# Opening of a sorted mixture of experts: the token copy on VectorE, register loads and fixed products moved, the router chain in four pieces, a new order of turns

### What is the reference?

```python
def _L0_ffn_ref(x, router_w, router_b, w1, b1, w2, b2):
    logits = jnp.einsum('bsd,de->bse', x, router_w) + router_b
    probs = jax.nn.softmax(logits, axis=-1)
    top1 = jnp.argmax(probs, axis=-1)
    out = jnp.zeros_like(x)
    for i in range(E):                      # E = 8, hidden 512
        h = jnp.einsum('bsd,df->bsf', x, w1[i]) + b1[i]
        a, g = jnp.split(h, 2, axis=-1)
        y = jnp.einsum('bsh,hd->bsd', a * jax.nn.sigmoid(g), w2[i]) + b2[i]
        out = out + jnp.where((top1 == i)[..., None], y, 0.0)
    return out
...
x = x + _L0_ffn_ref(_layernorm(x, axis=-1), L0_ffn_router_w, L0_ffn_router_b, L0_ffn_w1, L0_ffn_b1, L0_ffn_w2, L0_ffn_b2)
```

### What does the change do?

VectorE takes over the copy of the sorted tokens from PSUM to `Sorted.xT`, after it has written `begins`. TensorE's two products of the fixed window for block 0 stand ahead of its register loads. ScalarE reads its register and copies the first spare weights ahead of the copy of `expert_of`. The router chain on VectorE, before one step of the stream, is four. TURNS and HUMS are new for all four engines and the whole program; HUMS has 104 ones in place of 112.

```diff
@@ -187,30 +187,29 @@
-TURNS = [[0, 1, 1, 3, 1, 1, 3, 2, 2, 2, 1, 1, 1, 6, 1, 3, 3, 2, 2, 1, 1, 5, 1, 2, 1, 2, 6, 1, 1, 1, 1, 1, 1, 1, 2, 4, 2, 4, 3,
...
+TURNS = [[2, 2, 1, 2, 1, 2, 1, 1, 1, 1, 2, 2, 1, 6, 1, 1, 1, 1, 1, 1, 1, 1, 1, 1, 1, 1, 1, 5, 1, 1, 3, 2, 1, 2, 1, 1, 3, 2, 3,
...
@@ -954,9 +953,9 @@
 
         PLACED = {n: i + 1 for i, n in enumerate((
             "shares", "slot_of", "place0", "place1", "begin", "is_early", "count", "weights", "early", "latest", "overflow", "begins",
-            "y0"))}
+            "xT", "y0"))}
         DRAWN = {n: i + 1 for i, n in enumerate((
-            "picks_T", "place_bf0", "place_bf1", "xT", "expert_of", "w0", "bias0", "back", "w1", "bias1", "bias2", "w2", "w_out",
+            "picks_T", "place_bf0", "place_bf1", "w0", "expert_of", "bias0", "back", "w1", "bias1", "bias2", "w2", "w_out",
             "bias3", "w3", "yT", "y1"))}
         SORTED_PSUM = {n: i + 1 for i, n in enumerate(("picks_T", "xT", "back", "expert_of", "bias0", "bias3", "y0", "y1"))}
         NBLK = F0 // 128
@@ -976,7 +975,7 @@
 
         def windows(begins):
 
-            return [(0, slice(0, S)), (E0, bass.ds(begins[0], S))] + [(e, bass.ds(begins[e], S)) for e in range(1, E0)]
+            return [(E0, bass.ds(begins[0], S))] + [(e, bass.ds(begins[e], S)) for e in range(1, E0)]
 
         def sorted_pe(pe, at, z):
 
@@ -1032,12 +1031,8 @@
             ins.then_inc(sorted_psum, 1)
             yield
             yield from hums(z, 1, 3)
-            pe.wait_ge(placed, PLACED["begins"])
-            _, from_ = nc.values_load_multi_w_load_instructions(
-                begins[0:1, 0:E0], engines=[mybir.EngineType.PE], min_val=0, max_val=TOKENS,
-                skip_runtime_bounds_check_because="they are counts of the 256 tokens, made on the chip from one-hot rows")
             gates_ps, values_ps, out_ps = z.bank[0], z.bank[1], streams[1].bank[2]
-            first, *others = windows(from_)
+            first = (0, slice(0, S))
 
             def window_pe(dst, part, b, window):
                 e, at_ = window
@@ -1045,22 +1040,27 @@
                 if e == E0 - 1:
                     ins.then_inc(z.sem["f_psum"], 1)
 
+            pe.wait_ge(placed, PLACED["xT"])
+            pe.wait_ge(zero_set, 1)
+            for come in experts_in:
+                pe.wait_ge(come, 16)
+            window_pe(gates_ps, "gate", 0, first)
+            window_pe(values_ps, "value", 0, first)
+            pe.wait_ge(placed, PLACED["begins"])
+            _, from_ = nc.values_load_multi_w_load_instructions(
+                begins[0:1, 0:E0], engines=[mybir.EngineType.PE], min_val=0, max_val=TOKENS,
+                skip_runtime_bounds_check_because="they are counts of the 256 tokens, made on the chip from one-hot rows")
+            others = windows(from_)
             def bias_block_pe(b):
                 for part, at_ in (("gate", 0), ("value", TOKENS)):
                     ins = nc.tensor.matmul(bias_psum[b][:, at_:at_ + TOKENS], pair_bias(part, b), Sorted.expert_of, start=True,
                                            stop=True)
                 return ins
 
-            pe.wait_ge(drawn, DRAWN["xT"])
-            pe.wait_ge(zero_set, 1)
-            for come in experts_in:
-                pe.wait_ge(come, 16)
             for b in range(NBLK):
                 if b:
                     pe.wait_ge(biased, 2 * b - 1)
-                window_pe(gates_ps, "gate", b, first)
-                if b == 0:
-                    window_pe(values_ps, "value", b, first)
+                    window_pe(gates_ps, "gate", b, first)
                 pe.wait_ge(drawn, DRAWN["w%d" % b])
                 for n, window in enumerate(others):
                     if b == 0 and n == 4:
@@ -1139,15 +1139,13 @@
                 act.wait_ge(placed, PLACED["place%d" % i])
                 nc.scalar.copy(Sorted.place_bf[:, i, :], Sorted.place[:, i, :]).then_inc(drawn, 1)
                 yield
-            drawn_act("xT", "xT", Sorted.xT[:, 0:TOKENS], streams[1].bank[3][:, 0:TOKENS])
-            yield
-            drawn_act("expert_of", "expert_of", Sorted.expert_of, z.bank[2][0:PARTS * E0, 0:TOKENS])
-            yield
             act.wait_ge(placed, PLACED["weights"])
             for come in experts_in:
                 act.wait_ge(come, 16)
             from_ = act.value_load(begins[0:1, E0:E0 + 1], min_val=0, max_val=(E0 - 1) * X0)
             spare_act(0, 256)
+            yield
+            drawn_act("expert_of", "expert_of", Sorted.expert_of, z.bank[2][0:PARTS * E0, 0:TOKENS])
             yield
             drawn_act("bias0", "bias0", Sorted.bias[:, 0, :], bias_psum[0])
             yield
@@ -1210,12 +1211,12 @@
             nc.vector.tensor_scalar(picks[:, z.i, :].rearrange("p (k e) -> p k e", k=PARTS),
                                     r.unsqueeze(1).broadcast_to([128, PARTS, E0]), best, None,
                                     ALU.is_equal).then_inc(z.sem["r_step"], 1)
+            yield
 
         def sorted_dve(dve, at, z):
             x_stats_dve(dve, at, z)
             yield
-            picks_dve(dve, at, z)
-            yield
+            yield from picks_dve(dve, at, z)
             normed_dve(dve, at, z, z.x, z.xn)
             yield
             if z.i:
@@ -1250,6 +1251,9 @@
             done("latest")
             nc.vector.tensor_scalar(begins[:, 0:1], latest, float(S), None, ALU.add).then_inc(placed, 1)
             nc.vector.tensor_copy(begins[:, 1:E0], begin[:, 1:E0]).then_inc(placed, 1)
+            yield
+            dve.wait_ge(sorted_psum, SORTED_PSUM["xT"])
+            nc.vector.tensor_copy(Sorted.xT[:, 0:TOKENS], streams[1].bank[3][:, 0:TOKENS]).then_inc(placed, 1)
             yield
             for b in range(NBLK):
                 gate, value = z.bank[0][:, 0:TOKENS], z.bank[1][:, 0:TOKENS]
```

More of the change, by code:

```diff
@@ L187 @@
 V_BIAS = ["L0x", "L1a", "L1x", "L2a"]
-TURNS = [[0, 1, 1, 3, 1, 1, 3, 2, 2, 2, 1, 1, 1, 6, 1, 3, 3, 2, 2, 1, 1, 5, 1, 2, 1, 2, 6, 1, 1, 1, 1, 1, 1, 1, 2, 4, 2, 4, 3,
[20 rows of a table removed]
-HUMS = ['0000110000010100001101101101011110011110111111111011110011000001000011111100101001001100110000000000000000000000000000010001010010001101111000000000000010000000000000000100010100000010000100000001100000000011001001000',
-        '00000000000000110101000000011110000001001000000001101010010000000000000000000000000000000000000000000000000000000000000011000001111010000000000000000000000100000110000110000101000000100000000000001101100']
+TURNS = [[2, 2, 1, 2, 1, 2, 1, 1, 1, 1, 2, 2, 1, 6, 1, 1, 1, 1, 1, 1, 1, 1, 1, 1, 1, 1, 1, 5, 1, 1, 3, 2, 1, 2, 1, 1, 3, 2, 3,
[19 rows of a table added]
+HUMS = ['1000110001101001000111001111111110001110111111110111000101000111100111111100110000000111110000000000000000000000000000000001100010001111100000000000000000100010010000100000010101100000001010000000000000010011000010000',
+        '00001000000000001001000000110101100000001000001010001000011000000000001000000000000000000000000000000000000000000000101100010001111100000000000010000000000000001000000000000100000100100000100000011111101']
 HUM_START = 8
```

### What did one profiled run look like?

One profiled execution on the slowest core, in us unless ns is written; L12 is line 12 of the kernel. 1 busy time (PEld: TensorE's weight loads), 2 busy tenths in 40 slices (PEclk: granted clock), 3 DMA queues, 4 the chain that ended last, 5 costly groups with the idle time before them and its releaser, 6 DMA issues.

```text
span 234.4 us, 5297 instructions; the slowest of 8 cores (232.4 to 234.4 us)
## 1 busy us (share of the span) xinstructions
PE 214.1 (91%) x2025; PEld 159.5 (68%) x2039; DVE 150.3 (64%) x490; ACT 114.1 (49%) x295; POOL 39.7 (17%) x93
## 2 busy tenths in 40 slices
PE   7989789889999997999999997789899998989995
PEld 3457358548999862675887554556797785759995
DVE  5275897652781179968654457797599246667654
ACT  3555467134320135968934454564368745454331
POOL 4152500200000040002032120001444230110000
PEclk9999999999999999999999999799999999999999
DMA  6999999940000078000000000000000000000000
GB/s 120 274 336 329 338 253 287 323 150 0 3 0 1 3 239 298 3 0 4 3 0 3 1 1 0 0 3 3 0 3 0 3 0 1 0 3 0 1 3 24
DMA packets 4615, 17.65 MB, mean 75 GB/s; under 512 B 1259, under 2 KB 2155, under 8 KB 3822
## 3 DMA queue, kind: packets, MB, share of 16 engines
q1 hardware_dynamic: 4590, 17.31, 23.8%
HBM read 17.13 MB, written 0.13 MB: 74 GB/s over the span
## 4 chain that ended last, share of the span: by engine, by line
PE 63%; DVE 20%; ACT 5%; issue 4%; DMA 3%; POOL 2%; SPq 1%; ACTq 0%; POOLq 0%; DVEq 0%
PE ps L604 5%; PE ps L596 5%; PE ps L1044 4%; PE ps L485 4%; PE ps L562 4%; PE ps L1093 3%; DMA small<-in_small 3%; PE ps L1316 3%; PE ps L1335 3%; PE ps L1336 3%; DVE smx L690 3%; DVE p L694 2%; PE ps L497 2%; DVE p L1870 2%; PE ps L1496 1%
## 5 line engine op out<-in xcount | busy, mean ns | idle before, releaser
L466 POOL TENSOR_TENSOR rstd<-mv,neghalf 128x1 f32<-128x1 f32 x34 | 18.7, 551 | 135.6 <-DVE mv L462 130.5
L485 PE MATMUL ps<-zeros_bf 128*128 128x512 bf16 x90 | 27.8, 382 | 0.7 <-issue 0.3
L596 PE MATMUL ps<-consts,p 128*128 128x128 f32 (+1 forms) x128 | 20.1, 287 | 4.5 <-ACT p L661 4.4
L661 ACT ACTIVATE p<-p 128x308 f32<-128x308 f32 (+1 forms) x32 | 17.2, 545 | 12.5 <-DVE p L694 11.7
L596 PEld LDWEIGHTS ps<-consts,p 128*128 128x128 f32 (+1 forms) x128 | 14.3, 146 | 11.6 <-ACT p L661 8.2
L690 DVE TENSOR_REDUCE smx<-ps 128x4 f32<-128x308 f32 (+1 forms) x32 | 18.0, 574 | 3.5 <-PE ps L562 3.3
L668 ACT COPY pT<-ps 77x512 f32<-77x512 f32 (+1 forms) x32 | 17.5, 577 | 1.1 <-PE ps L596 0.7
L694 DVE TENSOR_TENSOR p<-ps,smx 128x308 f32<-128x308 f32 (+1 forms) x32 | 17.9, 569 | 0.0
L1044 PE MATMUL ps<-p,w_all 128*128 (+1 forms) x128 | 16.4, 277 | 0.1
L604 PE MATMUL ps<-pT,spread 128*32 128x128 f32 (+1 forms) x320 | 16.2, 279 | 0.0
L1044 PEld LDWEIGHTS ps<-p,w_all 128*128 128x128 f32 x128 | 15.2, 192 | 1.0 <-ACT pT L1130 0.6
(11 more groups left out here) (358 smaller groups left out, 469.6 us busy)
## 6 DMA issues: line engine op xcount, KB each, us to landing
w_all<-in_w SPq DMA_DIRECT2D x4, 1536.0 KB, 16.9
w_all<-in_w SPq DMA_DIRECT2D x1, 3076.0 KB, 12.4
w_all<-in_w SPq DMA_DIRECT2D x1, 2048.0 KB, 15.7
w_all<-in_w SPq DMA_DIRECT2D x5, 256.0 KB, 10.4
w_all<-in_w SPq DMA_DIRECT2D x1, 768.0 KB, 9.7
w_all<-in_w SPq DMA_DIRECT2D x1, 512.0 KB, 6.8
wide_bias<-in_wide_bias SPq DMA_DIRECT2D x1, 384.0 KB, 7.9
wt<-in_qw SPq DMA_DIRECT2D x1, 384.0 KB, 4.2
```

Of the source, the lines that this page charges most:

```text
L466: nc.gpsimd.tensor_tensor(z.rstd, z.mv[:, 1:2], neghalf[:, :], ALU.pow).then_inc(z.sem["rstd"], 1)
L485: nc.tensor.matmul(z.bank[bank][:, a:512], zeros_bf[:, 0:128], zeros_bf[:, a:512], start=True, stop=True)
L596: ins = nc.tensor.transpose(z.bank[t][0:c.nk, j * S:(j + 1) * S], z.p[:, t, j * c.nk:(j + 1) * c.nk], ident)
L661: nc.scalar.activation(pv, pv, of_table(ACT.Exp), scale=c.scale).then_inc(z.sem["p_ready"], 1)
```

### How long did it take before?

| what | value |
|---|---|
| time, median of 3 runs | 236.37 us (235.42 to 237.2) |
| profiled execution | 236.16 us, span 234.4 us on its slowest core |
| TensorE, products | 214.1 us busy (91% of the span), 2025 instructions |
| VectorE | 150.3 us (64%), 490 |
| ScalarE | 114.1 us (49%), 295 |
| GpSimd | 39.7 us (17%), 93 |
| chain that ended last | TensorE 63%, VectorE 20%, ScalarE 5%, issue 4%, DMA 3% |
| products of zeros (the profile's line 485) | 27.8 us in 90 records |

### Faster or slower?

Run time went down by 1.1%.

The changed kernel takes 233.89 us (median of 4 runs, 233.78 to 235.3) against 236.55 us of the kernel before in the same session: a ratio of 0.9886, 95% interval [0.9858, 0.9914], or 2.66 us less. The profiled execution took 233.78 us.

What follows compares the result with a forecast made beforehand. Where the change acts, the prediction took the two sequences' shared engines and the path hops between them as the bound; 0.5 + 0.9 = 1.4 us took 236.4 to 235.0, a slight lean made it 234.8, range 232.3 to 237.2.

Steps and rivals of the forecast that it cites:

- the lean: Whole program: eight filler products fewer were taken to move the forecast slightly to the good side, from 235.0 to 234.8 us.
- The router chain of the first sequence cut in four: Ahead of the first mixture: second sequence's residual sum starts at about 44.4 us, not 44.99; some 0.5 us off the path.
- Token copy on VectorE, register loads and fixed products moved: Sorting before the first mixture's run-time windows: they start near 52.1 us, where the first product stood at 53.00; 0.9 us off.
- The new turns and filler products of the whole program: All engines, whole program: the new layout could give or take a microsecond that the profile rows can't price.
- The gain of the opening is kept to the end of the mixture and nothing new hides it: Behind the run-time windows' start: TensorE is busy 21.33 of 22 us, so the 0.9 us stays to the mixture's end.
- The way to the other side: Remaining 180 us: waits block the other sequence's ready work, 0.3 us at a dozen places; about 238.5 us; over 1% slower: 0.14.

### Why the prediction came out as it did: the opening was sized rightly, the new order of the rest was not

The forecast was 234.8 us with a range of 232.3 to 237.2; measured were 233.89 us, 2.66 less than before (ratio 0.9886 [0.9858, 0.9914]). The direction and the range held, though the gain is 1.1% and the forecast gave its largest chance to a change within 1%. The sum behind it, 1.6 us with the lean for the turns and fillers, covered only half of the 3.34 us that the cores at full clock gained.

**The main cause.** On cores at full clock (mean granted clock 0.997 or more) the span fell from about 233.0 to 230.1 us, and two parts of nearly equal size made it: the first mixture's opening with what is ahead of it, and the new order and fillers of the blocks behind it. Counted from the first sum into `x`, with the new opening and the old later order and fillers the last sum came 1.82 us earlier than before; with the old opening and the new later order and fillers, 1.55 us; with both, 3.34 us. The device time of the slowest core follows this only because the half-clock stretches (granted clock 0.50) of the third attention, some 135 to 165 us into the span, stayed short. With the new opening alone they lasted up to 17 us on the worst core, and the kernel took 238.18 us against 237.13 before (ratio on record 1.0023 [0.9995, 1.0052]): the whole gain was given back.

**The router chain of the first sequence cut in four, so that the second sequence's residual sum need not wait for its end: about 0.5 us.** The size is right, the way only in part. Issued in one piece again, the sum came 0.62 us later, and 0.47 us of that were left at the mixture's end. But the forecast saw the sum start right behind its products, without the wait of 0.62 us; it still waits 0.45. What moved are the products, which end 0.73 us earlier with the new order and fillers ahead of them; with the chain in one piece the sum stood 1.05 us behind them. The half microsecond of the split was measured in that new order, not in the old one.

**Token copy on VectorE, register loads and fixed products moved: 0.9 us.** Right. With these put back the mixture ended 0.79 us later and the last sum 0.97. The reasoning also held in its detail: tokens and spare weights are ready early, and TensorE's own register load is what is left, with 1.32 us from the end of `begins` to the first run-time product instead of 2.13.

**A further 0.3 us ahead of the mixture** was not in the sum. With the router chain in one piece the trailing stream still entered the mixture 0.30 us earlier than before. It comes from the new order and the moved fillers in the blocks ahead, which no run took apart.

**The new turns and filler products of the whole program, said to give or take a microsecond and put at 0.2 us of gain.** This is the term that failed: it was 1.5 us behind the mixture alone. Its ground was wrong too, since eight filler products more are issued and not eight fewer; that the lean was to the right side is luck. 0.37 us of it arise on the leading stream's way to the third attention and 1.10 in that attention, where each stream's VectorE work is a chain of dependent short steps. The same 75 VectorE instructions for both streams took 29.89 us in place of 30.99, and 29.90 with the new order and the old fillers, so this part is the order's. The trace of before had that room in its rows: VectorE was idle for 6.39 us of the stretch, and I never looked behind the mixture.

**The gain of the opening is kept to the end of the mixture and nothing new hides it.** True at full clock, to the end of the kernel even: 1.61 us at the mixture's end became 1.82 at the last sum with the old later order. It is not true of the time, because the slowest core sets it and may lose more at half clock than the lead is worth. In the kernel with the new opening alone, 17 us at half clock put one core 4.7 us further behind another that did the same work.

**Order or fillers.** With the new order throughout and the old fillers behind the mixture, the kernel took 236.33 us (0.9942), and in eight of ten executions the worst core's mean clock was 0.978. With the new fillers and the old later order it took 236.05 us (0.9926), but the worst clock was 0.985 in nine of ten and 0.993 in the other. The fillers do most for the clock: in 26 executions of the five kernels with the new later fillers the worst core was below 0.985 once, in 53 of the three kernels with the old ones 40 times. The order helps there too, as with the new opening the worst profiled core had 17 us at half clock with neither and 10.2 with the order alone (in another session, on another chip). On cores at full clock the two don't add up. Measured at the last sum against the new opening alone, the new order by itself brings 0.79 us, the new fillers by themselves cost 0.24, and both together bring 1.52. The order shortens the third attention with either set of fillers; behind it, up to the last sum, the new order loses 0.64 us with the old ones.

**The way to the other side**, ready work stuck behind a wait of the other stream at a dozen places: seen at most once, and small. From the mixture's end to its sum ahead of the third attention the trailing stream takes 58.94 us in place of 57.94; the attention behind it then takes this stream 24.37 us in place of 26.84. A time no better than before was near all the same, by another way, the clock.

**What stays open.** Which of the fillers holds the clock, their number (67 in place of 60) or their places; which engine's turns shorten the third attention; and why in one execution some cores fall to half clock and others do not, though all run the same program. The four cases of order and fillers were also not timed in one session; only the comparison with the kernel before is common to them.

### What carries over to other kernels?

When a change comes with a new issue order for the whole program, price the order where an engine idles between short dependent steps, wherever that is, and not only where the new code stands. Before counting on a saving, look at each core's granted clock and at where the low stretches lie: a lead of 2 us in one block is worth nothing if a later block then runs 17 us at half clock on one of eight cores. Compare traces of cores at full clock, stage by stage and from a common mark behind the start; there 0.3 us is seen, where times of the slowest core needed a whole per cent.

### What did the runs show of the hardware that was not expected?

- A half-clock stretch costs less than half of its length: 17 us of it put a core 4.7 us back, 10.2 us 3.2, and 6.8 us 2.1. At full clock TensorE had room in them: another core of the same execution did the work of those 17 us in 12.33, with TensorE busy 10.44.
- Up to the last product, all low stretches of the profiled executions started between 142 and 153 us, in the third attention, and lasted 3.4 to 17 us; which cores had one, and how many, differed from execution to execution.
- On cores at full clock the opening and the later blocks are nearly additive (1.82 and 1.55 us alone, 3.34 together), the order and the fillers of the later blocks are not (0.79 and -0.24 us alone, 1.52 together).
- A profile can miss a seventh of one group's records: on the profiled core of before 90 of 104 filler products, with 27.8 us busy, where another core of the same execution has all 104 and 31.6 us.
